# Two pairs of batches staggered through attention, experts and layers, with the experts run by pairs

### What does this kernel compute?

```
xn   = layernorm(x)
att  = gated linear attention(xn), causal, 16 heads of 8, then a projection
x    = mixture of experts(layernorm(xn)): a router picks 2 of 8 experts for every position;
       each expert is 128 -> 512 -> gelu -> 128; outputs weighted by the router, plus att
xn   = layernorm(x)
l1   = linear attention(xn): exp features, no mask, 16 heads of 8, a projection
for l in 0, 1:                              # two layers, on xn
    y  = shift_token(y) -> q, k, v (8 heads of 64), l2norm, rotary, attention in windows of 64
    y += out @ wo
    y += ffn(layernorm(shift_token(y)))     # 128 -> 2 x 341, a * gelu(g), -> 128
out  = x + l1 + y
```

### Which lines change?

Each engine gets its own list. Routing, slots and expert tiles are made per pair of batches: twice 23 slot tiles (`PAIR_TILES`), 46 in all, with two sets of DRAM rows. The first pair is normed, routed and scattered first; the second pair's norms, routing and scatter (in four parts) stand beside the first pair's attention. Experts start at item 2 of the first attention. The first pair's gathers, combines and norm stand beside the second attention's items, the second pair's beside layer 0 of the first pair (gathers behind steps 2 and 4, norm and combine behind steps 5 and 6). The layers become one run of 32 steps in the order layer, pair, tile, batch: a pair's feed-forward part lies beside the other pair's tiles. The second pair's linear attention moves to the end, from step 33. Constants for the layers are loaded and made later, the two norms at the start take their variances from one pass of statistics (`twice`), the gate's sigmoid is made with Tanh instead of Exp and a reciprocal, and PSUM banks of the feed-forward and linear parts alternate between the two batches of a pair. Buffers move in the arena.

The diff, cut to its core (the loading order, the arena and most renamed buffers are left out):

```diff
-TOKENS = B * T
-SLOT_TILES = 2 * TOKENS + E - 1
+TOKENS = U * T
+PAIR_TILES = 2 * TOKENS + E - 1
+SLOT_TILES = PAIRS * PAIR_TILES
...
+STEPS = {
+    "PE": (("project_qk", 0), ("transpose_probs", 3), ("early", 0), ("scores", 2), ("transpose_out", 4), ("project_v", 0),
+           ("weigh_values", 3), ("transpose_qk", 1), ("project_out", 4)),
+    "ACT": (("raw", 0), ("probs_moved", 3), ("early", 0), ("squares", 0), ("out_moved", 4), ("values", 0), ("exps", 2), ("qk_moved", 1)),
+    "DVE": (("rotate", 1), ("rotate1", 0), ("early", 0), ("less_max", 2), ("sums", 0), ("normalise", 3), ("updated", 4)),
+    "POOL": (("early", 0), ("inverse_norms", 1), ("scale", 1), ("rotate2", 0)),
+    "SP": (("values_before", 0), ("early", 0)),
+}
+LAST = 4
+LINEAR = ("l1_qkv", "l1_feat", "l1_kv", "l1_num", "l1_oT", "l1_out")
...
 def tile_number(b, l, t):
-    return (l * T + t) * B + b
+    return ((l * PAIRS + b // U) * T + t) * U + b % U
 def tile_of(k):
-    return k % B, k // TILES, k // B % T
+    return k // (U * T) % PAIRS * U + k % U, k // TILES, k // U % T
...
+    def qkvg(k, **on):
+        put("qkvg", k, **on)
+        if k % T == T - 1:
+            put("gate_tanh", k // T, **on)
+    def items(p, after):
         for i in range(ITEMS + 1):
             if i < ITEMS:
                 if i % 4 == 1 and i > 4:
+                    put("from_state", (p, i // 4))
+                put("from_tile", p * ITEMS + i)
             if i:
+                put("summed", p * ITEMS + i - 1)
                 if i % 4 == 0:
+                    put("attended", (p, i // 4 - 1))
+            after(i)
+    def beside_first(i):
+        if i < ITEMS and i % 4 == 0:
+            put("scatter", 1, i // 4)
+        experts(i >= 2)
+    def beside_second(i):
+        if i in (0, 4):
+            put("gather", i // 4)
+        if i in (9, 13):
+            put("combine", (i - 9) // 4)
+            put("norm1", (i - 9) // 4)
+        experts(1)
+    first, second = range(U), range(U, B)
+    for b in first:
+        put("norm_x", b)
+    for b in first:
+        put("norm_xn", b)
+        put("norm_xhat", b)
+    for b in second:
+        put("norm_x", b)
+    put("consts", 0)
+    for b in first:
+        put("xn_T", b)
+        put("xhat_T", b)
+    for b in first:
+        put("logits", b)
+    put("choose", 0)
+    for k in range(4):
+        qkvg(k, on=("PE",))
+    put("route", 0)
+    for k in range(4):
+        qkvg(k, on=("ACT", "DVE"))
+    for c in range(4):
+        put("scatter", 0, c)
+    for k in range(4, U * T):
+        qkvg(k)
+    for b in second:
+        put("norm_xn", b)
+        put("norm_xhat", b)
+    for b in second:
+        put("xn_T", b)
+        put("xhat_T", b)
+    for name in ("gates", "gating"):
+        for b in first:
+            put(name, b)
+    for b in second:
+        put("logits", b)
+    put("choose", 1)
+    for b in first:
+        put("elu", b)
+    put("route", 1, on=("PE",))
+    for b in first:
+        put("q_T", b)
+        put("states", b)
+    put("route", 1, on=("DVE",))
+    items(0, beside_first)
+    for name in ("att_T", "project0"):
+        for b in first:
+            put(name, b)
+            experts(1)
+    put("tables", 0)
+    for k in range(U * T, B * T):
+        qkvg(k)
+        experts(1)
+    for name in ("gates", "gating", "elu"):
+        for b in second:
+            put(name, b)
+            experts(1)
+    for b in second:
+        put("q_T", b)
+        put("states", b)
+    items(1, beside_second)
+    for b in first:
+        put("state_T", b, 0)
+    for name in ("att_T", "project0"):
+        for b in second:
+            put(name, b)
+            experts(1)
+    experts(SLOT_TILES)
+    put("layers", 0)
+    beside = {}
+    def at_step(s, where, *stage):
+        beside.setdefault((s, where), []).append(stage)
+    def linear(p, s):
+        at_step(s, "late", "l1_start", p)
+        for j, name in enumerate(LINEAR):
             for u in range(U):
+                at_step(s + (j + u) // 2, "late", name, p * U + u)
+    linear(0, 0)
+    for b in second:
+        at_step(2 * b - 2, "late", "gather", b)
+        at_step(b + 3, "late", "combine", b)
+        at_step(b + 3, "late", "norm1", b)
+        at_step(b + 4, "late", "state_T", b, 0)
+    for l in range(L):
+        for p in range(PAIRS):
+            s = tile_number(p * U + U - 1, l, T - 1) + LAST
+            for u in range(U):
+                at_step(s + u, "late", "shift", p * U + u, l)
+                at_step(s + 2, "late", "normed_T", p * U + u, l)
+                for j in range(3):
+                    at_step(s + 3, "late", "hidden", p * U + u, l, j)
+                at_step(s + 4, "early", "ffn_out", p * U + u, l)
+                if l + 1 < L:
+                    at_step(s + 4, "late", "state_T", p * U + u, l + 1)
+                else:
+                    at_step(s + 4, "late", "final", p * U + u)
+    linear(1, L * TILES + 1)
+    for s in range(L * TILES + LAST + 4):
+        for engine, operations in STEPS.items():
+            for name, behind in operations + (("late", 0),):
+                if name in ("early", "late"):
+                    plan[engine].extend(beside.get((s, name), ()))
+                elif 0 <= s - behind < L * TILES:
+                    plan[engine].append((name,) + tile_of(s - behind))
...
-        SHIFT_BANK, HNT_BANK, OUT_BANK, STATE_BANK = 3, 3, 3, 0
-        HIDDEN_BANKS = ((0, 1), (4, 5), (0, 1))
-        def lin(c):
-            return ps[:, c, :]
+        SHIFT_BANK, HNT_BANK, OUT_BANK, STATE_BANK = (3, 3), (6, 7), (6, 7), (3, 7)
+        HIDDEN_BANKS = ((0, 1), (6, 7), (4, 5))
+        def state_bank(b, inst):
+            return XT_BANK if inst == 0 and b < U else STATE_BANK[b % U]
+        LQ, LK, LV, LKV, LNUM, LOT, LOUT = 6, 7, 3, 3, (6, 7), 3, 6
...
-                def scatter():
-                    pool.wait_ge(zeros_stored, 16)
-                    pool.wait_ge(slots_ready, 1)
-                    for n in range(TOKENS):
-                        for c in range(2):
-                            g.indirect_dma_start(slot_rows[:], bass.IndirectOffsetOnAxis(ap=slot[:, c, n:n + 1], axis=0),
-                                                 tiles(xhat, n // T, n % T), None).then_inc(scattered, 16)
+                def scatter(p, c):
+                    if c == 0:
+                        pool.wait_ge(zeros_stored, 16 * PAIRS)
+                        pool.wait_ge(xhat_ready, U * (p + 1))
+                        pool.wait_ge(slots_ready, p + 1)
+                    for n in range(p * TOKENS + c * U, p * TOKENS + (c + 1) * U):
+                        for i in range(2):
+                            g.indirect_dma_start(slot_rows[p][:], bass.IndirectOffsetOnAxis(ap=slot[:, i, n:n + 1], axis=0),
+                                                 tiles(xhat, n // T, n % T), None).then_inc(scattered[p], 16)
...
+                    if b % U == 0:
                         for i in range(MOE_SLOTS):
-                            pool.wait_ge(y_stored[i], 16 * ((SLOT_TILES - 1 - i) // MOE_SLOTS + 1))
...
-                    if name == "moe_done":
-                        pool.wait_ge(y0_done, SLOT_TILES)
-                        pool.wait_ge(normT_ready, 2 * B)
-                        for b in range(B):
+                    if name == "layers":
+                        pool.wait_ge(proj_done, B)
+                        for u in range(U):
                             for t in range(2):
-                                g.memset(v_own(b, t).rearrange("p (h d) -> p h d", h=H1)[:, :, D1:DV], 1.0)
-                            g.memset(vb[:, b], 0.0).then_inc(v_marked, 1)
+                                g.memset(v_own(u, t).rearrange("p (h d) -> p h d", h=H1)[:, :, D1:DV], 1.0)
+                            g.memset(vb[:, u], 0.0).then_inc(v_marked, 1)
+                    if name == "l1_start":
+                        if i:
+                            pool.wait_ge(k_transposed, L * TILES)
+                        for u in range(U):
+                            g.tensor_copy(l1buf("kve", i * U + u)[:, P:HV], headmask).then_inc(kve_marked, 1)
...
+                    if twice:
+                        v.tensor_scalar(ve[:, b, 1], mv[:, b, :, 1], 1.0 + EPS, EPS * EPS, ALU.mult, ALU.add)
...
```

More of the change, by code:

```diff
@@ L90, in shape_constants, with put @@
     return (c, np.ascontiguousarray(rot, dtype=np.float32).reshape(P, -1), band.astype(np.float32))
[L95 to L113, removed]
+STEPS = {
[8 more added lines that the diff above has]
+LINEAR = ("l1_qkv", "l1_feat", "l1_kv", "l1_num", "l1_oT", "l1_out")
 def tile_number(b, l, t):
-    return (l * T + t) * B + b
+    return ((l * PAIRS + b // U) * T + t) * U + b % U
 def tile_of(k):
-    return k % B, k // TILES, k // B % T
+    return k // (U * T) % PAIRS * U + k % U, k // TILES, k // U % T
 def make_plan():
-    plan, at = [], [0]
+    plan, at = {engine: [] for engine in STEPS}, [0]
+    def put(name, *rest, on=tuple(STEPS)):
```

(97 more changed lines are left out.)

363 lines of the change are left out of this document (180 added, 183 removed).

### Where does the old version spend its time?

One profiled execution on the slowest core, in us unless ns is written; L12 is line 12 of the kernel. 1 busy time (PEld: TensorE's weight loads), 2 busy tenths in 40 slices (PEclk: granted clock), 3 DMA queues, 4 the chain that ended last, 5 costly groups with the idle time before them and its releaser, 6 DMA issues.

```text
span 845.4 us, 13387 instructions
## 1 busy us (share of the span) xinstructions
PE 599.2 (71%) x4976; PEld 439.4 (52%) x4976; DVE 481.9 (57%) x999; ACT 352.0 (42%) x610; POOL 421.0 (50%) x299
## 2 busy tenths in 40 slices
PE   0550478958988201378899899976676999998676
PEld 0440357857777200145666676663334667777443
DVE  5688184392650015525765577853345698886443
ACT  0201014657454201244556466632234676765311
POOL 3237840104400476358667668921434799995310
PEclk9995599999999755579999999999898999999999
DMA  9511304565654211000010111100000011110000
GB/s 276 170 48 50 116 1 127 145 171 164 178 157 126 64 51 28 3 11 7 21 26 14 26 27 27 27 1 1 6 7 6 21 27 40 27 40 15 0 26 25
DMA packets 37173, 48.65 MB, mean 58 GB/s; under 512 B 4675, under 2 KB 26358, under 8 KB 37110
## 3 DMA queue, kind: packets, MB, share of 16 engines
q1 hardware_dynamic: 35062, 43.61, 18.7%
q0 software_dynamic: 2048, 4.20, 1.7%
HBM read 32.08 MB, written 8.26 MB: 48 GB/s over the span
## 4 chain that ended last, share of the span: by engine, by line
PE 56%; DVE 16%; POOL 11%; issue 7%; ACT 5%; DMA 4%; SPq 1%; DVEq 0%; POOLq 0%
PE ps L1319 11%; PE ps L1482 6%; POOL slot_rows L651 4%; POOL arena L662 4%; PE ps L1522 3%; PE ps L1451 3%; PE ps L1459 3%; PE ps L1570 3%; PE ps L1719 3%; DMA arena<-slot_rows 3%; PE ps L1550 3%; PE ps L1408 2%; PE ps L1708 2%; PE ps L1488 2%; PE ps L1709 2%
## 5 line engine op out<-in xcount | busy, mean ns | idle before, releaser
L1319 PE MATMUL ps<-cst,arena 128*128 128x128 f32 x775 | 119.8, 286 | 79.8 <-DVE arena L1028 24.3
L1319 PEld LDWEIGHTS ps<-cst,arena 128*128 128x128 f32 x775 | 90.5, 145 | 116.1 <-DVE arena L940 28.0
L679 POOL TENSOR_TENSOR rn<-ssq,cst 128x16 f32<-128x16 f32 x32 | 96.8, 3024 | 17.9 <-DVE ssq L1172 16.2
L673 POOL TENSOR_TENSOR arena<-arena,tabs 128x512 f32<-128x512 f32 x64 | 94.2, 1491 | 18.5 <-ACT arena L782 18.4
L686 POOL TENSOR_TENSOR arena<-arena,rn 128x1024 f32<-128x1024 f32 x32 | 72.9, 2279 | 45.6 <-DVE arena L1163 42.2
L1154 DVE TENSOR_TENSOR arena<-arena,tabs 128x1024 f32<-128x1024 f32 x32 | 44.3, 1383 | 54.3 <-ACT arena L782 54.3
L1319 PE MATMUL ps<-cst,xn 128*128 128x128 f32 x48 | 11.4, 382 | 86.9 <-DVE xn L940 83.7
L1482 PE MATMUL ps<-wqkv,arena 128*128 128x512 f32 x128 | 64.2, 626 | 7.1 <-ACT arena L773 3.3
L782 ACT ACTIVATE arena<-ps 128x1024 f32<-128x1024 f32 x32 | 32.8, 1025 | 69.4 <-PE ps L1482 69.4
L644 POOL TENSOR_TENSOR arena<-arena 128x1152 f32<-128x1152 f32 x16 | 34.7, 2188 | 46.5 <-DVE arena L1028 26.7
L1319 PEld LDWEIGHTS ps<-cst,xn 128*128 128x128 f32 x48 | 7.7, 194 | 89.1 <-DVE xn L940 68.2
(11 more groups left out here) (191 smaller groups left out, 1392.2 us busy)
## 6 DMA issues: line engine op xcount, KB each, us to landing
arena<-in_pack SPq DMA_DIRECT2D x39, 515.0 KB, 3.8
arena<-arena SPq DMA_DIRECT2D x56, 130.0 KB, 2.3
slot_rows<-arena SPq DMA_DIRECT2D x1, 2496.0 KB, 10.8
arena<-slot_rows SPq DMA_DIRECT2D x39, 64.0 KB, 3.6
out_rows<-arena SPq DMA_DIRECT2D x39, 64.0 KB, 3.3
wqkv<-in_L_ffn_wqkv SPq DMA_DIRECT2D x1, 1536.0 KB
x<-in_x SPq DMA_DIRECT2D x2, 512.0 KB, 7.8
out<-x SPq DMA_DIRECT2D x4, 256.0 KB, 2.3
```

What stands on the lines that cost most here:

```text
L673: last = g.tensor_tensor(o[:, :, :, a:a + HD], q[:, :, :, c:c + HD], bc(tabs[:, l, 1, t, :, a:a + HD], 2, H1), ALU.mult)
L679: g.tensor_tensor(rn[:, b % 2], ssq[:, b % 2], mhalf, ALU.pow).then_inc(rn_ready, 1)
L1319: return nc.tensor.transpose(dst, src, ident)
```

### What were the times without the change?

| | before |
|---|---|
| profiled execution | 847.17 us, span 845.4 us |
| mean granted TensorE clock | 0.909 of full speed |
| TensorE (PE) busy | 599.2 us (71% of the span) |
| VectorE (DVE) busy | 481.9 us (57%) |
| GpSimd (POOL) busy | 421.0 us (50%) |
| ScalarE (ACT) busy | 352.0 us (42%) |
| longest shares of the chain that ended last | PE 56%, DVE 16%, POOL 11%, issue 7% |

### What was expected?

TensorE idles at the start, between experts and layers, and between layers. Start 24 us less, experts to layers 57 less, seven slot tiles 25 more: layer 0 near 296 instead of 351; layers 460: 756 us, 715 to 800 in 8 of 10.

### Faster or slower?

Change in run time: -8.5%.

| | us | ratio to the kernel before, 95% interval |
|---|---|---|
| kernel before, 10 runs | 850.17 (845.48 to 864.44) | |
| changed kernel, 10 runs | 788.83 (772.66 to 794.66) | 0.9154 (0.9095 to 0.9214) |
| forecast | 756 (715 to 800) | |

The change made the kernel faster. Stage lengths come from the profiled executions (after: 790.45 us, span 788.6 us).

What follows compares the result with a forecast made beforehand.

Steps and rivals of the forecast that it cites:

- the 90 us at the layers' border: Between the two layers: TensorE busy only 60.48 of 90.30 us; the layers were forecast without this gap.
- The layers: 460 us, 40 us of idle and 5 us for gathers: Layers: 415 us of TensorE work stays, about 40 us idle at start and end, 5 for gathers: 460 instead of 494.
- Without the gap between the layers: Layers: of 79 us of TensorE idle, about 40 us was expected to remain, at the start and the end.
- Experts to layers: 57 us off: Between experts and layers: gathers and norms go beside second attention and layer 0; about 20 of 77 us stay.
- Start: 24 us less, seven more slot tiles: 25 us more: Start: 20 us off for scatters, 12 for norms and tables, 8 back; experts: seven more slot tiles at 3.6 us each.
- strongest way to no gain: Expert steps stall attention's queues, 60 us; layers stay at 494 us: 850 us in all; within 1% 0.03, slower 0.03.

### Why was the prediction right in direction and near the upper bound in size?

The forecast was 756 us, 715 to 800; measured were 788.83 us. Direction and range held, the range because it reached 44 us above the forecast; the terms did not hold, and the cause of the gain was not in the sum.

**The main cause.** The gain, 61 us by the medians, splits in the order in which parts were taken back: some 41 us for the feed-forward part's new form, some 20 us for what was not taken back, and about nothing for the stagger. The layers' feed-forward part now takes two batches in one step, with PSUM banks that alternate between them, so that TensorE runs twelve hidden pieces back to back and 48 output matmuls (24 for each batch) in one stretch of 5.37 us, where before one batch went through product, output, addition, transposes and norm while TensorE waited. A kernel with the stagger undone (all gathers exposed between experts and layers, feed-forward parts behind the tiles, linear attention beside layer 0) still took 784.6 us; the same kernel with the feed-forward part one batch behind another in the shared banks took 825.96 us, 41 us more, and its layers 483.9 us instead of 444.3. Five steps (one for each tile) across the layers' border show it most directly: 127.4 us in the kernel before, 98.0 with the new form, 127.0 with the old form put back. Steps and banks were put back together; which of the two carries more wasn't tried apart, and the old form wasn't put back in the changed kernel itself, where the feed-forward parts stand beside tiles. There the profile shows the gain elsewhere: the layers start 61.5 us earlier and last as long as before, and on this reading what the feed-forward form saves there is lost again to the two waits below. The prediction read the 90 us at the layers' border as a gap to be filled from the other pair, and never priced the feed-forward part's own order.

**"The layers: 460 us, 40 us of idle and 5 us for gathers" is the step that failed.** They took 498.7 us with 78 us of TensorE idle, 39 us more than forecast; the time came only 33 us over since the layers started 6 us earlier than forecast (289.9 against 296). Two costs stand there instead, both in GpSimd's queue, on which every tile's inverse norms and scale depend:

- The second pair's gathers and norms beside layer 0 were priced at 5 us. With them moved ahead of the layers, the layers took 456.6 us, 42 us less, and started only 31 us later; that kernel took 780.72 us. The 5 us were given without working, beside a GpSimd that the prediction itself had as busy for 95.08 of 104.70 us; eight gathers hold its queue for 11.8 us, and what counts is that TensorE's next transposes wait for an operation behind them: it sat idle for 8.4 us there.
- The feed-forward norm's power stood ahead of the next tile's inverse norms. Put behind them, with nothing else changed, the layers took 476.9 us and the kernel 769.28 us (ratio 0.9087, against 0.9154).

**"Without the gap between the layers" was worth little.** With five empty steps put back between the layers the kernel took 796.97 us, 8 us more by the medians and as the traces show it, 23 us by the ratios (0.9424 against 0.9154). With the feed-forward parts put wholly behind the tiles it took 768.71 us (ratio 0.9102), not more than with them beside the tiles.

**"Experts to layers: 57 us off."** The earlier start was right: with all gathers exposed the layers start at 344.0 us, in the changed kernel at 289.9. But of these 54 us the layers lose 44, and exposing the gathers costs the kernel 12 us (800.8 us), by the ratios 25 (0.9449 against 0.9154).

**"Start: 24 us less, seven more slot tiles: 25 us more."** The first slot tile is loaded 47 us earlier, but with all four batches routed and scattered ahead of the first attention the kernel took 789.09 us and its layers started at 289.5 us: in the traces the head is not on the path, though by the ratios (0.9333 against 0.9154) that kernel is 15 us slower. The experts' stretch is 207.5 us for 46 tiles, 4.5 us each, against 179.6 us for 39, 4.6 each. At this pace seven more tiles would make 32 us, an estimate; a kernel with fewer tiles wasn't tried. The two terms of the forecast cancelled each other; on the chip the last slot tile was loaded 18 us earlier (256.4 us instead of 274.3), and the way from there to the layers fell by 44 us (77.1 to 33.5) instead of 57. That the start of the layers came out within 6 us of the forecast is luck: three terms were each off by 3 to 22 us and made up for each other.

**The prediction's strongest way to no gain was half right.** It had the layers stay at 494 us because the feed-forward parts keep TensorE waiting for PSUM banks. They stayed (498.7 us), but the two kernels above put 42 and 22 us of that down to GpSimd's queue. Its other half, 60 us more for the experts, did not come: a tile took 4.5 us, before 4.6.

**What stays open.** With everything named undone, the kernel took 825.96 us against 845.65 for the kernel before in the same session. In the profiled executions the layers then start at 337.7 us instead of 351.4 and take 483.9 us instead of 494.0; what makes these 24 us among the loads, the statistics made once, the tile order by pairs and the linear attention's banks was not tried apart. Nor was the feed-forward norm's power put later together with the second pair's gathers ahead of the layers, though the two waits lie in different steps.

### What carries over to other kernels?

Overlap is priced at the queue in which the moved work is put: ask which engine's next instruction stands behind it and who waits for that one, not how busy the engine is. And where a stage's chain goes back and forth between engines, give it two independent items at a time with buffers of their own before moving it beside other work: here that was worth 41 us, and the stagger of gathers, feed-forward parts and linear attention nothing that is clear of the noise (788.83 against 784.6 us by the medians, 0.9154 against 0.9262 by the ratios). A start that moves by 60 us shows nothing until the part behind it is measured too.

### What did the runs show of the hardware?

A wait of TensorE costs more than its length. Behind a wait of 8.4 us for GpSimd, eight transposes took 1.97 us and the eight matmuls of an output projection 1.72 us, where undisturbed steps show 1.02 and 0.89 us. The granted clock of this stretch is 0.50, which is 1.2 GHz, the lower of the clock's two levels; where TensorE had worked on without such a wait it is 1.00, 2.4 GHz:

```profile
371.30:375.00 3.70, 3.69 (x17) 3.69 (x18) 0.00 (x0) 1.20 (x2) 2.40 (x2) 0.50 0.00 0
446.00:448.00 2.00, 2.00 (x21) 2.00 (x19) 1.93 (x5) 1.50 (x3) 2.00 (x3) 1.00 0.38 85
```

Over five steps of layer 0 (3 to 7) the granted clock is 0.78 in the changed kernel, which has the second pair's gathers and norms among them, and 1.00 in the kernel that has these ahead of the layers:

```profile
331.30:414.80 83.50, 52.49 (x506) 38.77 (x505) 45.72 (x88) 34.15 (x45) 65.32 (x41) 0.78 0.11 27
362.10:407.00 44.90, 42.48 (x498) 29.95 (x497) 38.34 (x46) 29.89 (x39) 39.98 (x20) 1.00 0.14 31
```

So of the 39 us between them some 10 us are TensorE's own work at the lower clock (52.49 against 42.48 us for about 500 matmuls), and the rest is waiting. Small operations of GpSimd are long: a power of 128 x 16 values took 2.96 us in the mean of 32, and eight gathers, 0.94 to 1.99 us each with 0.30 us between them, 11.8 us.
